# Second context attention of a perceiver block: keys and values as three rounded products, values laid down by head parity, one more division on ScalarE

## The chip, the cores and the metric

The kernel runs on one NeuronCore of one Trainium2 chip. The metric is the device time of the whole program in microseconds (us); a median of three executions is given. The engines are named as in the profile: PE (TensorE, matmuls), PEld (its weight loads), DVE (VectorE), ACT (ScalarE), POOL (GpSimd), SP (SyncE, which issues the DMAs). A line such as L1515 is a line of the kernel before.

## What is computed

Two layers over `x` (8 batches, 64 tokens, 256 features) with a context `ctx` (8 batches, 256 tokens, 256 features). Layer 0: a post-norm block (a self attention over one token, a cross attention to the context, a ReLU feed-forward), a retention, and a feed-forward whose second expert has perturbed weights. Layer 1: a cross attention to the context with 16 heads of 16 features and a mask, a self attention with 16 heads of 64, and a mixture of 8 experts. The change lies in layer 1's cross attention, the "second attention":

```python
# L1_xattn: N_HEADS, N_UNITS = (16, 256), D_K = 16; per batch of 64 tokens and 256 context tokens
q = x @ Wq + bq;  k = ctx @ Wk + bk;  v = ctx @ Wv + bv          # by head
p = softmax(q @ k.T / 4 + where(mask == 0, -1e9, 0))
x = x + concat_heads(p @ v) @ Wo + bo
```

The perturbed weights of layer 0 need the values at given ranks of `|W1|` and `|W2|` (each 1024 x 256) and of the biases:

```python
a = abs(w); s = sort(a.ravel()); thr_bot = s[k - 1]; thr_top = s[n - k]
w = w + 0.8 * w * where(a >= thr_top, -1, where(a <= thr_bot, 1, 0))
```

## The kernel before

One program, with an instruction list of its own for each engine, written out by hand; semaphores join them. Each PSUM result has a name (`("dK", b)`, `("dS", b, s)`), and the order of the names in `job_order` gives each of them one of the eight banks in turn, so that a result can only be written when the one eight names earlier has been read.

**Search.** The ranks are found by 31 steps of a search over bits (two keys of 16 bits), each step a closed ring: DVE turns the totals into a new candidate (`next_bit`: L1509, L1515, L1520), ACT counts one row of keys with a Sign over 128x2048 (L1112), DVE compares three rows (L1572), PE counts those (L574) and sums over partitions (L580, the name `tot`). Other work is laid between the steps, in a fixed order. The last four steps stand beside the first expert's output product (L604) and the router's softmax: on ACT, between two Signs, stands the softmax's exponential (L1302), and DVE waits for that exponential ahead of the following `next_bit`. When the last step is done, DVE perturbs W1 and W2 (`perturb`, L1616 to L1619), and only then can PE run the second expert.

**Second attention.** It begins when the second expert is done, and handles the 8 batches in a pipeline two batches deep (`second_attention` on each engine). Two heads stand side by side on the partitions: `pair_diagonal` (POOL, L2172) lays the queries down twice, once with the odd and once with the even heads zero, so that one matmul over 32 partitions gives the scores of two heads. The four score tiles of a batch are s = 0 to 3. In a batch:
- PE: scores (`scores_pair`, L702), transposes of the last batch's probabilities (L624), keys of the next batch (L543, from `CTX` and `d_wk`, fp32), outputs of the batch before the last (`pv`, L716), values (L590, from `CTX` and `d_wv`, fp32).
- DVE: mask and row maximum (`masked`, L1714, L1719), copies of the transposes out of PSUM (L1735), reciprocals of the sums (`invert`, L1728), outputs (`attended`, L1652 twice and L1655: even and odd heads are picked out with a mask of ones and zeros). In the first three batches DVE also adds a bias to X and rounds two weights for the next stage.
- ACT: exponentials (L1132), copies of keys (L1104) and values (L1101) into `KQV`, and the second half of the division by the sums for s = 1 and 3 (`scale_last`, L1164).
- POOL: the rest of the division (`scale`, L2181: two halves for s = 0 and 2, one for s = 1 and 3), the diagonal queries, and eight subtractions for the next stage (`low_part`, L2200).

`pv` multiplies a head's 16 value columns, beside those of its neighbour, with the probabilities of both heads, 128 columns wide; of the 32 x 128 result only half is wanted, and `attended` selects it.

**Three-product matmuls.** Later stages already use `split_matmul` (L562): each operand is held as a high part, rounded to fp32r, and a low part, the rest; three fp32r matmuls (high by high, high by low, low by high) stand for one fp32 matmul.

Of the kernel before, what the change touches and what calls it, by code (L numbers as in the profile page):

```python
# [267 lines left out]
def _build(nc, A, out, ctx):  # L268
# [17 lines left out]
    def region(stack, suffix, dt):  # L286
        def one(name, *shape):
# [7 lines left out]
                one("KQV", 4096))  # L295
    with ExitStack() as earlier:
        FV, FK, BIG, RB, RC, CTX, KQV = region(earlier, "", F32)
    FVr, FKr, BIGr, RBr, RCr, CTXr, KQVr = region(ctx, "_r", F32R)
# [4 lines left out]
    RA = sb("RA", [P, 7168])  # L303
# [63 lines left out]
    QP = KQV[:, 2048:2560].rearrange("p (b c g n) -> p b c g n", b=2, c=2, g=2)  # L367
# [8 lines left out]
    d_wq, d_wk, d_wv, d_wo = (part(RA, 512 * i, 2, 256) for i in range(4))  # L376
    d_mask = part(RB, 0, NB, SK)

# [83 lines left out]
    def _(sp):  # L462
# [36 lines left out]
        load(d_wk, "xk_w")  # L499
        load(d_wv, "xv_w")  # L500
# [21 lines left out]
    def _(pe):  # L522
# [62 lines left out]
        def values(p, wv, i):  # L585
# [6 lines left out]
            ins.then_inc(filled((p + "V", i)), 1)  # L592

# [90 lines left out]
        def second_attention():  # L684

            def turned_pair(b, s0):
                for s in (s0, s0 + 1):
                    pe.wait_ge(S("d_scaled"), 4 * b + s + 1)
                    if s > s0:
                        pe.wait_ge(S("d_scaled_act"), 2 * b + s // 2 + 1)  # L690
# [16 lines left out]
            def pv(b):  # L707
# [4 lines left out]
                for c in range(2):  # L712
                    for kc in range(2):
                        for s in range(4):
                            j = 4 * c + s
                            ins = pe.matmul(ps[32 * s:32 * s + 32, c * P:(c + 1) * P],  # L716
                                            VB[:, b % 2, kc, 32 * j:32 * j + 32],
                                            d_turned[b % 2][:, s, c * 256 + kc * P:c * 256 + (kc + 1) * P],
                                            start=(kc == 0), stop=(kc == 1))
                ins.then_inc(filled(("dO", b)), 1)  # L720

            for i in range(NB + 2):
                for s0 in (0, 2):
# [4 lines left out]
                    if s0 == 0 and i + 1 < NB:  # L728
                        keys("d", d_wk, i + 1)
                    if s0 == 0 and i > 1:  # L730
                        pv(i - 2)
                    if s0 == 2 and i < NB:
                        values("d", d_wv, i)
# [168 lines left out]
        loaded("xq_w", "xk_w", "xv_w")  # L902
        written(pe, ("dT", 0))
        fm(("dq", 0), d_wq, 0, FT, half[0])
        keys("d", d_wk, 0)
# [172 lines left out]
    def _(act):  # L1078
# [49 lines left out]

        def exponentials(b, n_s, s, src, r):
# [37 lines left out]
        def second_attention():  # L1167
            for b in range(NB):
                for s in range(4):
# [8 lines left out]
                    if s == 3:  # L1178
                        values_of("d", b)
# [115 lines left out]
        for f in range(1, 4):  # L1295
            gelu(0, 1, f)
        for g in range(NH):
# [109 lines left out]
    def _(dve):  # L1407
# [3 lines left out]
        scratch = KQV[:, 2048:4096]  # L1411
# [229 lines left out]
        def attended_first(b):  # L1641
            ps = finished(dve, ("aO", b))[:, 0:2 * SQ].rearrange("p (c n) -> p c n", c=2)
            bias = cols[:, COL_AT["cv_b"]:COL_AT["cv_b"] + 2]
            dve.tensor_tensor(FT[:, :, b * SQ:(b + 1) * SQ], ps, each(bias, SQ), ALU.add)\
               .then_inc(taken(("aO", b)), 1)

        def attended(p, b, even, vb):
            ps = finished(dve, (p + "O", b)).rearrange("p (c g n) -> p c g n", c=4, g=2)
            tok = slice(b * SQ, (b + 1) * SQ)

            for c in range(2):
                ins = dve.tensor_scalar(FT[:, c, tok], ps[:, c, 0, :], hmask[:, even:even + 1], col(vb, c),  # L1652
                                        ALU.mult, ALU.add)
            link(ins)
            ins = dve.scalar_tensor_tensor(out=FT[:, :, tok], in0=ps[:, 0:2, 1, :],  # L1655
                                           scalar=hmask[:, even + 1:even + 2], in1=FT[:, :, tok],
                                           op0=ALU.mult, op1=ALU.add)
            ins.then_inc(taken((p + "O", b)), 1)

        def first_attention():  # L1660
# [16 lines left out]
            for i in range(NB + 1):  # L1677
# [21 lines left out]
                if i > 0:  # L1699
                    attended_first(i - 1)  # L1700
# [613 lines left out]
```

## Time and profile before

| | |
|---|---|
| median of 3 runs | 564.0 us (563.44 to 568.64) |
| the profiled execution | 563.88 us, of which the span of the profile 562.0 us |
| busy, share of the span | PE 90%, DVE 74%, ACT 51%, POOL 21% |
| chain that ended last | PE 73%, DVE 18%, ACT 5%, issue 3% |
| last four steps of the search | candidates ready at 256.28, 263.11, 268.44 and 273.70 us; perturbing begins at 279.88 us |
| second attention | first scores at 318.29 us, the chain is PE alone from there to 376.94 us; last output product from 389.13 us |
| its first two products of keys or values on the chain | 1.92 us each, at 319.35 and 322.34 us |
| expert weights (`RA<-in_fw`) | first two issues at 313.45 us, 4.9 us to landing in the median |
| mean granted clock of PE | 0.961 of full speed |

The three runs agree but for one. The profiled execution is 1.88 us longer than its span, and times of the profile below are us from the start of the span. In a timeline row the columns are start, duration, engine, line, operation, output<-inputs, shapes, count; a bracket gives the idle time of the engine ahead of it and what ended it. PE's rows of fp32 products count two records for each matmul.

### The profile page before, as it was taken

To read this page: it belongs to the slowest core of one execution; us is meant where nothing else is said; L and a number is where in the kernel's file an instruction comes from. 1 tells how busy PE (TensorE), PEld (TensorE's weight loads), DVE (VectorE), ACT (ScalarE), POOL (GpSimd) and SP (SyncE) were. 2 spreads that over 40 slices of the span, in tenths; PEclk is the share of its full clock that TensorE was granted. 3 is DMA by queue.
4 is the path that set the end of the run, shared out by engine and by line. 5 is a ranking of instruction groups with operands and counts; after the bars stand their busy time and mean duration, and the time that the engine had idled before them with its cause. 6 is when DMAs were issued, how large, how long until landed. Compare 5 with 4: busy or idle time off the path is not lost.

```text
span 562.0 us, 12724 instructions
## 1 busy us (share of the span) xinstructions
PE 507.3 (90%) x5050; PEld 430.2 (77%) x5050; DVE 418.7 (74%) x1166; ACT 288.7 (51%) x588; POOL 117.7 (21%) x130
## 2 busy tenths in 40 slices
PE   4869988699899986999989999997799979999997
PEld 4748877588785765878878777776789879999897
DVE  3787898968784586555698499997897986874562
ACT  2346675642425766476432377773334345955650
POOL 0126744430001010000000289995000000000000
PEclk9969999879899988888999999999999999999999
DMA  8960000000020000400000730000020002242001
GB/s 271 418 241 3 1 3 2 3 1 1 1 76 1 1 1 2 97 1 1 3 1 1 305 145 1 2 1 2 2 77 1 2 2 76 76 150 76 0 2 39
DMA packets 8395, 29.36 MB, mean 52 GB/s; under 512 B 1808, under 2 KB 3472, under 8 KB 6032
## 3 DMA queue, kind: packets, MB, share of 16 engines
q1 hardware_dynamic: 8336, 28.55, 14.0%
q8 instruction: 41, 0.67, 0.5%
q14 instruction: 18, 0.15, 0.1%
HBM read 28.02 MB, written 0.52 MB: 51 GB/s over the span
## 4 chain that ended last, share of the span: by engine, by line
PE 73%; DVE 18%; ACT 5%; issue 3%; DMA 0%; SPq 0%; DVEq 0%; ACTq 0%
PE psum L562 22%; PE psum L543 16%; PE psum L604 7%; PE psum L590 5%; DVE RC L1572 5%; PE psum L574 4%; PE psum L624 3%; PE psum L553 3%; PE psum L702 3%; PE psum L777 2%; ACT RC L1112 1%; PE psum L534 1%; PE psum L716 1%; PE psum L580 1%; DVE PR L1995 1%
## 5 line engine op out<-in xcount | busy, mean ns | idle before, releaser
L1112 ACT ACTIVATE RC<-BIG,nbias 128x2048 bf16<-128x2048 uint16 x31 | 62.0, 2000 | 24.8 <-DVE nbias L1520 21.8
L1572 DVE TENSOR_SCALAR RC<-BIG,cand 128x2048 bf16<-128x2048 uint16 x93 | 67.6, 782 | 0.0
L574 PEld LDWEIGHTS psum<-onesb,RC 128*128 128x128 bf16 x1488 | 43.3, 96 | 13.8 <-issue 5.9
L574 PE MATMUL psum<-onesb,RC 128*128 128x1 bf16 x1488 | 45.6, 164 | 5.5 <-DVE RC L1572 3.9
L2181 POOL TENSOR_SCALAR PR<-PR,rinv 128x256 f32<-128x256 f32 x48 | 46.6, 984 | 11.8 <-DVE rinv L1728 11.6
L2153 POOL TENSOR_SCALAR PR<-PR,rinv 128x256 f32<-128x256 f32 x32 | 38.6, 1224 | 41.4 <-DVE rinv L1674 41.4
L1132 ACT ACTIVATE PR<-PR,nmx 128x256 f32<-128x256 f32 x64 | 32.0, 500 | 19.4 <-DVE nmx L1719 19.3
L543 PE MATMUL psum<-FT,RC 128*128 128x256 f32 x128 | 31.7, 402 | 3.6 <-DVE RC L1619 2.2
L543 PE MATMUL psum<-CTX,RA 128*128 128x256 f32 x128 | 32.7, 401 | 0.0
L543 PE MATMUL psum<-FT,RA 128*128 128x256 f32 x112 | 29.1, 415 | 2.8 <-ACT FT L1101 2.8
L1094 ACT ACTIVATE lnv<-mv,eps 128x2 f32<-128x2 f32 x20 | 5.9, 293 | 50.1 <-DVE mv L1425 46.3
L604 PE MATMUL psum<-RC,BIG 128*128 128x256 f32 x128 | 31.3, 398 | 0.0
L543 PEld LDWEIGHTS psum<-FT,RC 128*128 128x128 f32 x128 | 24.5, 197 | 8.8 <-DVE RC L1619 3.6
L590 PE MATMUL psum<-RA,CTX 128*128 128x256 f32 x128 | 30.7, 383 | 0.0
L624 PE MATMUL psum<-ident,PR 128*128 128x128 f32 x192 | 29.1, 288 | 0.3 <-POOL PR L2181 0.2
L2172 POOL TENSOR_TENSOR KQV<-FV,hmask 128x128 f32<-128x128 f32 x16 | 6.1, 405 | 110.7 <-DVE FV L1795 110.7
L1714 DVE CUSTOM_DVE_ANT_0 PR<-psum,RB,rany 128x256 f32<-128x256 f32 x64 | 28.4, 480 | 1.1 <-PE psum L624 0.9
L543 PEld LDWEIGHTS psum<-FT,RA 128*128 128x128 f32 x112 | 22.8, 210 | 7.2 <-ACT FT L1101 4.0
L624 PEld LDWEIGHTS psum<-ident,PR 128*128 128x128 f32 x192 | 21.3, 145 | 8.4 <-issue 5.0
L604 PEld LDWEIGHTS psum<-RC,BIG 128*128 128x128 f32 x128 | 24.7, 199 | 3.2
L543 PEld LDWEIGHTS psum<-CTX,RA 128*128 128x128 f32 x128 | 24.4, 199 | 3.3 <-issue 0.3
L590 PEld LDWEIGHTS psum<-RA,CTX 128*128 128x128 f32 x128 | 24.1, 193 | 3.4 <-issue 0.3
(278 smaller groups left out, 1259.4 us busy)
## 6 DMA issues: line engine op xcount, KB each, us to landing
RA<-in_fw SPq DMA_DIRECT2D x8, 1024.0 KB, 4.9
RC<-in_ffn_w SPq DMA_DIRECT2D x2, 1024.0 KB, 11.6
RA<-in_lin_w SPq DMA_DIRECT2D x2, 1024.0 KB, 18.4
CTX<-in_ctx SPq DMA_DIRECT2D x1, 1792.0 KB, 16.2
rows<-in_rows SPq DMA_DIRECT2D x1, 1674.0 KB, 6.9
RB<-in_mask SPq DMA_DIRECT2D x2, 512.0 KB, 6.4
RC<-in_eq_w SPq DMA_DIRECT2D x1, 1024.0 KB, 4.7
RC<-in_ek_w SPq DMA_DIRECT2D x1, 1024.0 KB, 7.0
```

The source lines that it names most:

```text
L543: ins = pe.matmul(ps[:, c, :], w[:, k, (c0 + c) * P:(c0 + c + 1) * P], src[:, k, tok], start=(k == 0), stop=(k == 1))
L562: ins = pe.matmul(dst, lhs(a), rhs(b), start=(first and n == 0), stop=(last and n == 2))
L574: ins = pe.matmul(ps[:, q:q + 1], smask[:, q, i * P:(i + 1) * P], onesb[:], start=(i == 0), stop=(i == 15))
L590: ins = pe.matmul(ps[:, kt, :], CTX[:, k, at:at + P], wv[:, k, :], start=(k == 0), stop=(k == 1))
L604: ins = pe.matmul(ps[:, j, :], hid[:, k, at:at + P], w2[:, k, :], start=(k == 0), stop=(k == 2 * n_f - 1))
L624: ins = pe.transpose(ps[:, i * P:(i + 1) * P], src[:, i * P:(i + 1) * P], ident[:])
L1112: act.activation(smask[:, 0, :], KEY[:, 0, :], ACT.Sign, bias=nbias[:], accum_out=signs[:])\
L1132: ins = act.activation(PR[:, r, pr * 256:(pr + 1) * 256], src[:, pr * 256:(pr + 1) * 256], ACT.Exp, bias=nmx[:, b % 2, j:j + 1], accum_out ...
L1572: dve.tensor_scalar(smask[:, q, :], key(q, phase), cand[:, q:q + 1], None, ALU.is_lt)\
L1714: ins = dve.tensor_tensor_reduce(PR[:, s, pr * 256:(pr + 1) * 256], ps[:, pr, :], d_mask[:, b, :], rany[:, b:b + 1], -3.0e38, ALU.add, ALU ...
L2153: ins = pool.tensor_scalar(at, at, rinv[:, b % 2, 2 * s + pr:2 * s + pr + 1], None, ALU.mult)
L2181: ins = pool.tensor_scalar(at, at, rinv[:, b % 2, 2 * s + pr:2 * s + pr + 1], None, ALU.mult)
```

## The change

Keys and values of the second attention become three-product matmuls. Their operands are split once, ahead: ACT rounds the weights (1024 columns) and the context (two pieces of 2048 columns) between the last four Signs of the search, and POOL subtracts the rounded part from the original, one instruction for each piece; POOL also sets the new value buffer to zero. The high context takes 4096 columns of `RA`, the low one replaces `CTX` in place. `RA` also holds the expert weights of the last stage; SP now issues their first loads behind the last values product.

Values are laid down twice for each batch (`d_values`), once with the odd heads zero and once with the even heads zero, by two ACT instructions instead of one. `pv` then adds four products (two context tiles, two parities) of 64 columns each in PSUM instead of two of 128, and the result needs no selection: `attended` is one DVE instruction, the one the first attention already used. ACT takes over POOL's second half of the division for s = 2 as well. `QP` and the scratch area of the perturbing move inside `KQV`.

```diff
+    d_ctx = [part(RAr, 2048, 2, NB * SK), CTXr]
+    d_kv_raw, d_kv = RA[:, 512:1536], [RAr[:, 6144:7168], RAr[:, 512:1536]]
+    d_wk, d_wv = ([part(w, 512 * i, 2, 256) for w in d_kv] for i in range(2))
...
+        finished(sp, ("dV", NB - 1))
         for e in range(NE):
...
+        def split_keys(i):
+            pe.wait_ge(S("d_w_low"), 1)
+            pe.wait_ge(S("d_ctx_low"), 1 + i // 4)
+            ps = claim(pe, ("dK", i)).rearrange("p (c n) -> p c n", c=2)
+            tok = slice(i * SK, (i + 1) * SK)
+            for c in range(2):
+                for k in range(2):
+                    ins = split_matmul(ps[:, c, :], lambda a: d_wk[a][:, k, c * P:(c + 1) * P],
+                                       lambda b: d_ctx[b][:, k, tok], k == 0, k == 1)
+            ins.then_inc(filled(("dK", i)), 1)
...
                 for c in range(2):
-                    for kc in range(2):
+                    for n, (kc, g) in enumerate(((0, 0), (0, 1), (1, 0), (1, 1))):
                         for s in range(4):
                             j = 4 * c + s
-                            ins = pe.matmul(ps[32 * s:32 * s + 32, c * P:(c + 1) * P],
-                                            VB[:, b % 2, kc, 32 * j:32 * j + 32],
-                                            d_turned[b % 2][:, s, c * 256 + kc * P:c * 256 + (kc + 1) * P],
-                                            start=(kc == 0), stop=(kc == 1))
+                            at = c * 256 + kc * P + g * SQ
+                            ins = pe.matmul(ps[32 * s:32 * s + 32, c * SQ:(c + 1) * SQ],
+                                            d_values[:, b % 2, g, kc, 32 * j:32 * j + 32],
+                                            d_turned[b % 2][:, s, at:at + SQ],
+                                            start=(n == 0), stop=(n == 3))
...
-                        values_of("d", b)
+                        values_by_parity(b)
+                        scale_last(b, 2)
                         scale_last(b, 3)
...
         search()
-        search()
+        act.wait_ge(S("ld_xk_w"), 16)
+        act.wait_ge(S("ld_xv_w"), 16)
+        act.activation(d_kv[0], d_kv_raw, ACT.Copy).then_inc(S("d_w_high"), 1)
+        search()
+        high_context(0)
         act.wait_ge(S("c_shifted"), 1)
         act.activation(lgt[:, :, 0:8], lgt[:, :, 0:8], ACT.Exp).then_inc(S("c_exp"), 1)
         search()
+        high_context(1)
         search()
...
-                for pr in range(2 - s % 2):
+                for pr in range(1 if s else 2):
...
+        written(pool, ("bwo", 1))
+        pool.memset(d_values, 0.0).then_inc(S("d_zeros"), 1)
+        pool.wait_ge(S("d_w_high"), 1)
+        pool.tensor_tensor(d_kv[1], d_kv_raw, d_kv[0], ALU.subtract).then_inc(S("d_w_low"), 1)
+        for i in range(2):
+            pool.wait_ge(S("d_ctx_high"), i + 1)
+            tok = slice(i * 4 * SK, (i + 1) * 4 * SK)
+            pool.tensor_tensor(d_ctx[1][:, :, tok], CTX[:, :, tok], d_ctx[0][:, :, tok], ALU.subtract)\
+                .then_inc(S("d_ctx_low"), 1)
         second_attention()
```

`high_context(i)` is one ACT copy of `CTX` into `d_ctx[0]` for four batches. `split_values` is the same as `split_keys` with the context as the stationary operand.

ACT, at the last four Signs of the search, before (RC<-BIG is the Sign, lgt the router's exponential):

```order
L1101 ACTIVATE FV<-psum 128x2x256 [waits bank0_full]
L1112 ACTIVATE RC,signs<-BIG,nbias 128x2048 [waits cand_ready] x2
L1302 ACT_TABLE_LOAD
L1302 ACTIVATE lgt<-lgt 128x4x8 [waits c_shifted]
L1112 ACTIVATE RC,signs<-BIG,nbias 128x2048 [waits cand_ready] x2
```

The same place after (its lines are those of the changed kernel; RA_r is the high part):

```order
L1127 ACTIVATE FV<-psum 128x2x256 [waits bank0_full]
L1138 ACTIVATE RC,signs<-BIG,nbias 128x2048 [waits cand_ready]
L1344 ACTIVATE RA_r<-RA 128x1024 [waits ld_xv_w,ld_xk_w]
L1138 ACTIVATE RC,signs<-BIG,nbias 128x2048 [waits cand_ready]
L1337 ACTIVATE RA_r<-CTX 128x2x1024
L1348 ACT_TABLE_LOAD
L1348 ACTIVATE lgt<-lgt 128x4x8 [waits c_shifted]
L1138 ACTIVATE RC,signs<-BIG,nbias 128x2048 [waits cand_ready]
L1337 ACTIVATE RA_r<-CTX 128x2x1024
L1138 ACTIVATE RC,signs<-BIG,nbias 128x2048 [waits cand_ready]
```

Three copies moved in between the Signs, one of them ahead of the router's exponential.

POOL, between the retention and the second attention, before (FK<-FK,Z belongs to the retention, KQV<-FV,hmask are the diagonal queries):

```order
L2213 TENSOR_TENSOR FK<-FK,Z 128x2x256 [waits bank5_free]
L2213 TENSOR_TENSOR FV<-FV,Y 128x2x256 [waits bank3_free]
L2213 TENSOR_TENSOR FK<-FK,Z 128x2x256 [waits bank1_free]
L2172 TENSOR_TENSOR KQV<-FV,hmask 128x128 [waits bank1_free]
L2172 TENSOR_TENSOR KQV<-FV,hmask 128x128 x3
```

And after:

```order
L2247 TENSOR_TENSOR FK<-FK,Z 128x2x256 [waits bank1_free]
L2250 MEMSET KQV 128x2048 [waits bank5_free]
L2252 TENSOR_TENSOR RA_r<-RA,RA_r 128x1024 [waits d_w_high]
L2256 TENSOR_TENSOR CTX_r<-CTX,RA_r 128x2x1024 [waits d_ctx_high] x2
L2206 TENSOR_TENSOR KQV<-FV,hmask 128x128 [waits bank1_free]
```

Four instructions stand where POOL had none: a memset and three long subtractions, each released by ACT's copy.

## Rows read from the trace of the kernel before

**Rows 1.** Chain that ended last, one batch: start, us, what.

```profile
353.16 1.01 PE psum L716 x32
...
356.26 1.73 PE psum L590 x8
...
361.81 1.01 PE psum L716 x32
```

**Rows 2.** Timeline of DVE over the same batch.

```profile
352.22 0.48 DVE L1714 CUSTOM_DVE_ANT_0 PR<-psum,RB,rany 128x256 f32<-128x256 f32 x1
...
355.69 0.58 DVE L1652 TENSOR_SCALAR FT<-psum,hmask,cols 128x64 f32<-128x64 f32 x2
...
356.31 0.35 DVE L1655 SCALAR_TENSOR_TENSOR FT<-psum,hmask,FT 128x128 f32<-128x128 f32 x1
...
360.10 0.48 DVE L1714 CUSTOM_DVE_ANT_0 PR<-psum,RB,rany 128x256 f32<-128x256 f32 x1
```

**Rows 3.** Groups by line, 335.88 to 370.45 (four batches): busy, mean ns, idle before.

```profile
L2181 POOL TENSOR_SCALAR PR<-PR,rinv 128x256 f32<-128x256 f32 x25 | 23.7, 960 | 1.7 <-DVE rinv L1728 1.6
L1132 ACT ACTIVATE PR<-PR,nmx 128x256 f32<-128x256 f32 x34 | 17.0, 500 | 9.6 <-DVE nmx L1719 9.6
```

**Rows 4.** Chain, next stage: three-product matmuls.

```profile
403.83 5.77 PE psum L562 x48
```

**Rows 5.** Chain, first attention: output product of 64 columns.

```profile
52.35 0.58 PE psum L637 x32
```

**Rows 6.** Timeline of DVE, first attention: outputs in one instruction.

```profile
53.54 0.27 DVE L1644 TENSOR_TENSOR FT<-psum,cols 128x128 f32<-128x128 f32 x1
```

**Rows 7.** Timelines of ACT and of DVE, last steps of the search.

```profile
265.22 1.28 ACT L1302 ACT_TABLE_LOAD   x1
266.52 0.23 ACT L1302 ACTIVATE lgt<-lgt 128x32 f32<-128x32 f32 x1
268.44 2.00 ACT L1112 ACTIVATE RC<-BIG,nbias 128x2048 bf16<-128x2048 uint16 x1 [1.69 <-DVE nbias L1520]
...
267.97 0.17 DVE L1509 TENSOR_TENSOR fewer<-psum,kleft 128x8 f32<-128x8 f32 x1 [0.43 <-PE psum L580]
268.17 0.17 DVE L1515 SCALAR_TENSOR_TENSOR cand<-fewer,cur 128x8 f32<-128x8 f32 x1
...
273.43 0.17 DVE L1515 SCALAR_TENSOR_TENSOR cand<-fewer,cur 128x8 f32<-128x8 f32 x1
```

**Rows 8.** Timelines of POOL and of DVE, where both work.

```profile
202.32 1.27 POOL L2213 TENSOR_TENSOR FK<-FK,Z 128x512 f32<-128x512 f32 x1 [4.65 <-DVE Z L1825]
202.94 0.67 DVE L1515 SCALAR_TENSOR_TENSOR cand<-fewer,cur 128x8 f32<-128x8 f32 x1
...
113.75 3.72 POOL L2208 COPY BIG<-RC 128x2048 uint16<-128x2048 uint16 x2
115.58 1.90 DVE L1520 SCALAR_TENSOR_TENSOR nbias<-fewer,nnext 128x1 f32<-128x1 f32 x1
```

**Rows 9.** Groups by line and shape, whole span.

```profile
L1353 ACT ACTIVATE CTX_r<-RA 128x2048 fp32r<-128x2048 f32 x3 | 5.7, 1916 | 7.5 <-PE psum L562 7.5
L2172 POOL TENSOR_TENSOR KQV<-FV,hmask 128x128 f32<-128x128 f32 x16 | 6.1, 405 | 110.7 <-DVE FV L1795 110.7
L2200 POOL TENSOR_TENSOR RC_r<-RC,BIG_r 128x512 fp32r<-128x512 f32 x4 | 5.1, 1274 | 0.0
```

**Rows 10.** Timeline of PE at the end of the retention.

```profile
212.68 3.72 PE L553 MATMUL psum<-RB,RA 128*128 128x256 f32 x16
...
221.36 1.09 PE L812 MATMUL psum<-ident,RA 128*128 128x128 f32 x4 [3.70 <-DVE RA L1862]
223.28 5.97 PE L553 MATMUL psum<-RB,RA 128*128 128x256 f32 x16 [0.83 <-issue]
```

**Rows 11.** Timelines of POOL and of DVE, last batch.

```profile
384.35 2.72 POOL L2181 TENSOR_SCALAR PR<-PR,rinv 128x256 f32<-128x256 f32 x3 [1.50 <-DVE rinv L1728]
387.39 1.28 DVE L1735 COPY BIG<-psum 128x512 f32<-128x512 f32 x2
```

More of the change, by code:

```diff
@@ L375, in _build @@
     c_w2 = [part(RC, 2048, 8, 256), part(RC, 6144, 8, 256)]
-    d_wq, d_wk, d_wv, d_wo = (part(RA, 512 * i, 2, 256) for i in range(4))
+    d_wq, d_raw_wk, d_raw_wv, d_wo = (part(RA, 512 * i, 2, 256) for i in range(4))
     d_mask = part(RB, 0, NB, SK)
+    d_ctx = [part(RAr, 2048, 2, NB * SK), CTXr]
+    d_kv_raw, d_kv = RA[:, 512:1536], [RAr[:, 6144:7168], RAr[:, 512:1536]]
+    d_wk, d_wv = ([part(w, 512 * i, 2, 256) for w in d_kv] for i in range(2))
     e_raw = [RC[:, 2048 * i:2048 * i + 2048] for i in range(4)]
@@ L498, in _ @@
         load(d_wq, "xq_w")
-        load(d_wk, "xk_w")
-        load(d_wv, "xv_w")
+        load(d_raw_wk, "xk_w")
+        load(d_raw_wv, "xv_w")
         load(d_wo, "xo_w")
@@ L592, in values, with split_values @@
             ins.then_inc(filled((p + "V", i)), 1)
+        def split_keys(i):
[8 more added lines that the diff above has]
+            ins.then_inc(filled(("dK", i)), 1)
+        def split_values(i):
+            ps = claim(pe, ("dV", i)).rearrange("p (c n) -> p c n", c=2)
+            for kt in range(2):
+                tok = slice(i * SK + kt * P, i * SK + (kt + 1) * P)
+                for k in range(2):
+                    ins = split_matmul(ps[:, kt, :], lambda a: d_ctx[a][:, k, tok],
+                                       lambda b: d_wv[b][:, k, :], k == 0, k == 1)
+            ins.then_inc(filled(("dV", i)), 1)
         def ffn_in(name, w1, h):
@@ L728, in second_attention @@
                     if s0 == 0 and i + 1 < NB:
-                        keys("d", d_wk, i + 1)
+                        split_keys(i + 1)
                     if s0 == 0 and i > 1:
@@ L732, in second_attention @@
                     if s0 == 2 and i < NB:
-                        values("d", d_wv, i)
+                        split_values(i)
         loaded("ident", "v_w")
@@ L901, in _ @@
         ffn_out("c1", "c2", 1, 1, 4, c_hid[1], c_w2[1], [(1, 4)], lambda: d_turned_input(0))
-        loaded("xq_w", "xk_w", "xv_w")
+        loaded("xq_w")
         written(pe, ("dT", 0))
         fm(("dq", 0), d_wq, 0, FT, half[0])
-        keys("d", d_wk, 0)
+        split_keys(0)
         d_turned_input(1)
@@ L1127, in values_of, with values_by_parity @@
             copy_fm((p + "V", b), VB[:, b % 2])
+        def values_by_parity(b):
+            if b >= 2:
+                finished(act, ("dO", b - 2))
+            else:
+                act.wait_ge(S("d_zeros"), 1)
+            ps = finished(act, ("dV", b)).rearrange("p (m g n) -> p m g n", g=2, n=16)
+            for g in range(2):
+                dst = d_values[:, b % 2, g].rearrange("p c (m g n) -> p (c m) g n", g=2, n=16)
+                ins = act.activation(dst[:, :, g, :], ps[:, :, g, :], ACT.Copy)
+            ins.then_inc(taken(("dV", b)), 1)
         def exponentials(b, n_s, s, src, r):
@@ L1639, in perturb_second, with attended @@
                 perturb(src, size, dst, spare, 1, "w2_perturbed")
-        def attended_first(b):
-            ps = finished(dve, ("aO", b))[:, 0:2 * SQ].rearrange("p (c n) -> p c n", c=2)
-            bias = cols[:, COL_AT["cv_b"]:COL_AT["cv_b"] + 2]
+        def attended(p, b, vb):
+            ps = finished(dve, (p + "O", b))[:, 0:2 * SQ].rearrange("p (c n) -> p c n", c=2)
+            bias = cols[:, COL_AT[vb]:COL_AT[vb] + 2]
             dve.tensor_tensor(FT[:, :, b * SQ:(b + 1) * SQ], ps, each(bias, SQ), ALU.add)\
[L1645 to L1658, printed above, removed]
+               .then_inc(taken((p + "O", b)), 1)
         def first_attention():
```

26 lines of the change are left out of this document (15 added, 11 removed).

## The prediction

> **What bounds the kernel now.** I read the chain of waits first, then the timelines of the two places that the diff touches, then the groups by line for the durations. In the second attention the chain is PE alone from 318.29 to 376.94: one batch after another takes 8.65 us (from 353.16 to 361.81), and the keys and the values take 1.73 us each of it, the output product 1.01 us [rows 1]. Three others are close behind. DVE needs 7.88 us for a batch when it has no rounding to do (352.22 to 360.10) and runs without a gap there, because it lags behind PE after its two roundings; 0.88 us of it is the selection of outputs (355.69 to 356.57, where the next instruction starts) [rows 2]. POOL's divisions take 23.7 us for 25, 0.95 each, with almost no waiting [rows 3]. ACT has room: it waited 9.6 us in four batches for DVE's maxima [rows 3]. So the second attention pays for a saving only as far as PE, DVE and POOL all get it, and here all three do.
>
> The other place is the end of the search, and there the chain is a closed ring: what is added to DVE's or ACT's part of it moves everything behind it, since the perturbing, the second expert and the second attention hang on its end. A step takes 5.26 us (L1515 at 268.17, then at 273.43) [rows 7]. PE and POOL do not hide anything in it; POOL is idle there.
>
> **The change part by part: second attention.** Keys: 12 fp32r matmuls of 256 columns in place of four fp32 ones. 48 such matmuls took 5.77 us, 0.120 each [rows 4], so 1.44 us against 1.73: 0.29 saved, and the same for the values. The output product becomes 32 matmuls of 64 columns, twice the first attention's 16, which took 0.58 us [rows 5]: 1.16 us against 1.01, 0.15 lost; between 1.01 (as many columns as before) and 1.16 I take the upper end, since that row has the same shape. PE's batch falls by 0.43 to 8.22 us. Up to the scores of the last batch that is about 13 key and value products at 0.29 less five output products at 0.15, 3.0 us, and up to 0.7 us more from the first two of them, which took 1.92 us: 3.0 to 3.7.
>
> By the Trainium skill (TensorE: Matmul & The Clock Gate, "Back-to-back issue gap") a warm matmul of 256 columns follows the last after 256 / 2.4 + 2.5 ns, 0.109 us, which would give 1.31 us for the keys and an estimate of some 2 us more over sixteen products; the trace's 0.120 decides, and DVE would take most of that saving back.
>
> DVE: the selection (0.88) becomes one instruction of 0.27 [rows 6], about 0.23 after overlap: 0.65 saved for a batch. It has five of them behind it before the last batch starts: 3.2 us, and the lag it had means that this, not PE's 3.7, is what counts: 3.3 us. POOL loses one of six divisions (0.95 a batch) and is no bound any more. ACT gains work: one division (0.5) and a second instruction for the values (0.3), 0.8 us against 2.4 us of waiting a batch [rows 3]; it stands ahead of the next batch's first exponential, whose result DVE wants only two copies later, so I cost it at nothing; without that cover it is up to 0.3 us in a batch, 2 us in all.
>
> In the last batch one more selection goes (0.65), and POOL's three divisions, which ended at 387.07 just ahead of the last copies (387.39) [rows 11], become two with ACT doing the rest: 0.4 us, less the 0.15 of the last output product. The second attention gains 3.3 + 0.65 + 0.4 - 0.15 = 4.2 us; bounds 2.2 (ACT's cover fails) and 5.5 (PE's own saving in full, and the tail). Expert weights are now loaded behind the last values product, some 10 us before the second attention ends, land in 4.9 us and are first wanted in the stage after: nothing.
>
> **The change part by part: the search.** The memset falls near 230 us, where DVE waits anyway: nothing. The copy of the weights (1 us) follows the Sign of the candidate of 256.28, and POOL's subtraction of 1024 columns (2.4 us) ends near 262, before DVE has the totals for the candidate of 263.11: nothing. The two pieces of the context do not fit.
>
> A copy of 128x2048 to fp32r takes 1.92 us on ACT [rows 9]. POOL's subtraction of 2048 columns is not in the trace; 128 columns take 0.405 and 512 take 1.274, 2.26 ns a column [rows 9], so 0.405 + 1920 x 0.00226 = 4.75 us, or four times 1.274, 5.1 us. I take 4.8. And while POOL reads and writes SBUF, DVE's small instructions with two operands from SBUF stand still: L1515, which takes 0.17 us, took 0.67 beside POOL's subtraction and ended at 203.61, when POOL's, begun at 202.32, was over at 203.59; and L1520 on one column took 1.90 us from 115.58, to the end of POOL's second copy at 117.47 [rows 8]. L1515 is in every step of the ring.
>
> The Trainium skill (SBUF — State Buffer, "Who interferes with whom") says the same as a rule: a VectorE instruction with two SBUF inputs and a GpSimd one that reads SBUF use one shared interface, and the second to issue waits until the first has finished. The two cases in the trace agree; none is as long as 4.8 us.
>
> First piece: ACT is free at 265.22 (where the table load stood) [rows 7], copies until 267.14, POOL subtracts until 271.95. The exponential ends 1.92 us later than at 266.75, at 268.67, and DVE's normalisation behind it, which also has two-operand instructions, stops until 271.95; then the rest of it, L1509 and L1515 follow, about 0.5 us: L1515 at 272.45 in place of 268.17, 4.3 us late. Second piece: the Sign starts with the new candidate and frees ACT 2.1 us later, copy 1.92, subtraction 4.8: POOL is done 8.85 us after the candidate. The next L1515 came 5.0 us after it (268.44 to 273.43) [rows 7]: 3.85 us late. Together 8.1 us; with 5.1 for a subtraction 8.7, with 4.5 it would be 7.5. PE, which idles meanwhile, has nothing to move into the hole, as its queue is in order.
>
> **Sum.** 563.9 + 8.1 - 4.2 = 567.8 us, against the profiled execution's own 563.88; the median of the runs, 564.0, is the same within 0.1. A measurement of this kernel cannot tell less than about 1%, 5.6 us, from no change, so this is "within 1%", on the slow side.
>
> **Rivals.**
>
> 1. *The clock falls in the hole.* PE idled 3.70 us before 221.36, and then 16 matmuls that had taken 3.72 us took 5.97 [rows 10]. Here it should idle 3 to 4 us in each of the two holes (the 4.3 and 3.85 us above, less what its queue still holds). Behind the first, slow matmuls cost nothing, as the second blocking covers them. Behind the second they stand on the path: 1.5 to 2.3 us, 569.3 to 570.1; if ACT's cover also fails, 571 to 572. This is the case that ends more than 1% slower; it decides from 1.8 us of slow clock behind the second piece.
> 2. *No blocking for a whole long instruction.* If POOL lets DVE in between, the subtractions are hidden. What is left is the copy ahead of the exponential: it ends at 268.67, DVE's normalisation takes until 269.4, and L1509 stood at 267.97 after 0.43 of waiting [rows 7]: 1.4 us. 561.1, or up to 562 with some slowing. Against it speak both pairs of rows 8.
> 3. *Only one of the two pieces blocks*, because the order of POOL's start and L1515 is other than I think (the second has 0.9 us in hand): 564.
> 4. *The change does not shorten the second attention.* If ACT, between values and the next exponential, becomes what DVE waits for in each batch, 2 us are left of 4.2: 570.
> 5. *The second attention gains 6 us or more and rival 2 holds*: 559 or less. It needs DVE to have been waiting where the timeline shows no gap.
>
> **How the numbers follow.** Forecast (566.3 to 569.3) 0.46; rival 1 0.17; rival 4 0.05; rival 3 0.12; rival 2 0.15; rival 5 0.05. The predicted time is the forecast's, 567.8. The range 561.3 to 570.8 takes in rivals 2 and 3 for the most part and the nearer half of rivals 1 and 4. Slower by over 1% (above 569.6): most of rivals 1 and 4 and a little of the forecast, 0.22. Faster by over 1% (below 558.4): 0.04. Within 1%: 0.74.
>
> **What would show it.** In the profile after: ACT's two copies of 1.9 us between the last Signs; POOL's subtractions of 4.8 us each; L1515's successor taking 3 us or more twice, or DVE's normalisation of the router doing so; perturbing from 288 in place of 279.88; the first scores 8 us later; keys and values 1.44 us each in a batch of 8.2; the time from the first scores to the last output product 4.2 us shorter than the 70.8 before. It is wrong if POOL's subtractions and DVE's small instructions overlap freely, if a subtraction takes far from 4.8 us, or if the batch stays at 8.65.

## The result, and the profile after

The changed kernel takes 568.12 us (median of 20 runs, 566.42 to 574.95), the kernel before 566.15 us in the same comparison (563.21 to 572.52, 20 runs): a ratio of 1.006, 95% interval 1.0031 to 1.0089. Both kernels also have a slower state, and the ratio leaves out the runs in it, so it is not the quotient of the two medians. The change is clear of the interval but inside the prediction's bound of 1%: no change by that bound, on the slow side. The profiled execution of the changed kernel has a span of 565.2 us, 3.2 more than the 562.0 before.

The page of the changed kernel: busy time by engine, then the chain by engine.

```profile
PE 506.3 (90%) x5370; PEld 434.2 (77%) x5370; DVE 417.1 (74%) x1150; ACT 297.0 (53%) x607; POOL 123.6 (22%) x126
...
PE 68%; DVE 20%; ACT 7%; issue 4%; DMA 1%; SPq 0%; DVEq 0%; ACTq 0%
```

The totals say little: busy times hardly moved (DVE 418.7 before). Two places decide. First the end of the search, which [rows 7] show before. Timelines of the changed kernel, ACT first, then POOL, then DVE; the columns are start, duration, engine, line, operation, and in brackets the idle time before it with its releaser.

```profile
265.17 1.89 ACT L1337 ACTIVATE RA_r<-CTX 128x2048 fp32r<-128x2048 f32 x1
267.08 1.28 ACT L1348 ACT_TABLE_LOAD   x1
268.37 0.23 ACT L1348 ACTIVATE lgt<-lgt 128x32 f32<-128x32 f32 x1
...
267.14 4.50 POOL L2256 TENSOR_TENSOR CTX_r<-CTX,RA_r 128x2048 fp32r<-128x2048 f32 x1 [5.32 <-ACT RA_r L1337]
276.21 4.51 POOL L2256 TENSOR_TENSOR CTX_r<-CTX,RA_r 128x2048 fp32r<-128x2048 f32 x1 [4.57 <-ACT RA_r L1337]
...
269.16 2.50 DVE L1961 TENSOR_TENSOR sm<-lgt,sm 128x4 f32<-128x4 f32 x1
...
271.77 0.17 DVE L1556 TENSOR_TENSOR fewer<-psum,kleft 128x8 f32<-128x8 f32 x1
271.97 0.17 DVE L1562 SCALAR_TENSOR_TENSOR cand<-fewer,cur 128x8 f32<-128x8 f32 x1
...
278.95 0.17 DVE L1556 TENSOR_TENSOR fewer<-psum,kleft 128x8 f32<-128x8 f32 x1 [3.26 <-PE psum L585]
279.15 1.59 DVE L1562 SCALAR_TENSOR_TENSOR cand<-fewer,cur 128x8 f32<-128x8 f32 x1
```

A product of four elements a partition, L1961, takes 2.50 us, until POOL is done at 271.64; L1562 (the old L1515) takes 1.59 in place of 0.17, until POOL is done at 280.72. The steps from L1562 to L1562 are 9.08 (from 262.89) and 7.18 us where they were 5.33 and 5.26. Between them PE has a hole, then runs at half the clock, 1.2 GHz. Timeline of PE, and the same stretch in slices (PEclk is the granted clock, the third number from the end):

```profile
273.24 1.82 PE L579 MATMUL psum<-onesb,RC 128*128 128x1 bf16 x48 [3.50 <-DVE RC L1619]
274.92 3.76 PE L629 MATMUL psum<-RC,BIG 128*128 128x256 f32 x8
...
281.85 1.79 PE L579 MATMUL psum<-onesb,RC 128*128 128x1 bf16 x48 [0.92 <-DVE RC L1619]
283.50 1.97 PE L629 MATMUL psum<-RC,BIG 128*128 128x256 f32 x8
```

```profile
core 0: us, PE busy (x) PEld busy (x) DVE busy (x) ACT busy (x) POOL busy (x), PEclk, DMA share, GB/s
...
274.00:276.00 2.00, 1.93 (x34) 1.66 (x32) 1.65 (x8) 2.00 (x3) 0.00 (x0) 0.50 0.04 8
276.00:278.00 2.00, 2.00 (x6) 1.60 (x5) 0.00 (x0) 0.13 (x1) 1.79 (x1) 0.50 0.01 4
```

The perturbing starts at 287.03 in place of 279.88: the search has lost 7.15 us.

The second place is the second attention. Its first scores start at 325.44 (318.29 before, again 7.15). The chain there, start, duration, what:

```profile
325.44 1.07 PE psum L727 x7
...
333.17 1.22 DVE X L1787
...
335.53 1.10 ACT PR L1169 x5
...
337.67 0.72 ACT KQV L1130 x2
...
338.49 1.13 PE psum L727 x8
...
340.74 1.42 PE psum L567 x12
342.16 1.03 PE psum L742 x64
...
350.32 1.03 PE psum L742 x64
...
358.64 1.03 PE psum L742 x64
...
391.95 1.10 PE psum L742 x64
```

A product for keys or values takes 1.42 (1.73 in [rows 1]), the output product 1.03, a batch 8.16 and 8.32 us in the two that stand here and 8.07 and 8.05 in the next two, against 8.65. Ahead of that, up to 338.49, the chain runs through DVE (here its bias for X) and ACT's exponentials and copies, where before it was PE alone; PE waits there once, 0.39 us, for ACT's copy of keys. The first output product therefore starts 16.72 us after the first scores in place of 17.59: 0.87 gained, while the five products for keys and values ahead of it alone are 1.9 shorter. From the first scores to the last output product it is 66.51 us; before it was 70.84 (318.29 to 389.13). So the stage has gained 4.33 us, and 7.15 less 4.33 is 2.82, what is still missing when the last output product starts (391.95 against 389.13). The remaining 0.4 of the 3.2 is lost in small parts behind it, and no run shows why. The expert weights, whose first load SP now issues at 386.01 in place of 313.45, are not the reason: a load lands in 4.8 us in the median, and the chain has no wait for one behind that point.

### The profile page after: what moved, and what is told of

It reads as the page before. It is cut to its first block, busy times and chain, and to the rows that moved or that the text cites. A ratio compares the mean times of both kernels' runs of the same rounds, so it can differ in the third digit from the quotient of the medians.

```text
span 565.2 us, 13373 instructions
## 1 busy us (share of the span) xinstructions
PE 506.3 (90%) x5370; PEld 434.2 (77%) x5370; DVE 417.1 (74%) x1150; ACT 297.0 (53%) x607; POOL 123.6 (22%) x126
## 4 chain that ended last, share of the span: by engine, by line
PE 68%; DVE 20%; ACT 7%; issue 4%; DMA 1%; SPq 0%; DVEq 0%; ACTq 0%
PE psum L567 24%; PE psum L548 13%; PE psum L629 7%; DVE RC L1619 4%; PE psum L579 3%; PE psum L649 3%; PE psum L558 3%; PE psum L595 3%; PE psum L727 2%; ACT RC L1138 2%; PE psum L803 2%; DVE PR L1748 1%; PE psum L742 1%; PE psum L539 1%; DVE PR L2029 1%
## 5 line engine op out<-in xcount | busy, mean ns | idle before, releaser
L2187 POOL TENSOR_SCALAR PR<-PR,rinv 128x256 f32<-128x256 f32 x32 | 38.6, 1224 | 41.5 <-DVE rinv L1708 41.5
L2215 POOL TENSOR_SCALAR PR<-PR,rinv 128x256 f32<-128x256 f32 x40 | 38.4, 971 | 14.3 <-DVE rinv L1762 14.3
L629 PE MATMUL psum<-RC,BIG 128*128 128x256 f32 x128 | 33.3, 416 | 0.0
L629 PEld LDWEIGHTS psum<-RC,BIG 128*128 128x128 f32 x128 | 26.0, 210 | 3.6
L567 PE MATMUL psum<-RA_r 128*128 128x256 f32 x128 | 26.0, 294 | 0.0
L567 PE MATMUL psum<-RB_r,BIG_r 128*128 128x256 f32 x160 | 24.2, 284 | 1.8 <-DVE BIG_r L2062 1.8
L2114 DVE TENSOR_TENSOR BIG_r<-RC,BIG_r 128x512 fp32r<-128x512 f32 x32 | 20.5, 688 | 6.3 <-ACT BIG_r L1447 6.1
L567 PEld LDWEIGHTS psum<-RB_r,BIG_r 128*128 128x128 f32 x160 | 22.0, 191 | 2.5 <-issue 2.3
L585 PEld LDWEIGHTS psum<-cnt,onesf 128*128 128x128 f32 x62 | 11.9, 214 | 15.5 <-issue 14.2
```

Source lines behind the costliest of these rows:

```text
L567: ins = pe.matmul(dst, lhs(a), rhs(b), start=(first and n == 0), stop=(last and n == 2))
L629: ins = pe.matmul(ps[:, j, :], hid[:, k, at:at + P], w2[:, k, :], start=(k == 0), stop=(k == 2 * n_f - 1))
L2114: dve.tensor_tensor(f_hid[e % 2][1][:, f, :], f_act[e % 2][:, f, :], f_hid[e % 2][0][:, f, :], ALU.subtract).then_inc(S("f_low"), 1)
L2187: ins = pool.tensor_scalar(at, at, rinv[:, b % 2, 2 * s + pr:2 * s + pr + 1], None, ALU.mult)
L2215: ins = pool.tensor_scalar(at, at, rinv[:, b % 2, 2 * s + pr:2 * s + pr + 1], None, ALU.mult)
```

## The experiments

All were compared with runs of the kernel before on the same chip. The first four runs share one set of them (median 567.94 us, 29 runs), the last four share another (566.03, 35 runs). The granted clock over the whole span differs from run to run in every kernel, and the span with it: the kernel before spans 560.8 to 562.2 us at a clock of 0.960 to 0.961, 563.6 to 564.5 at 0.955 and 570.0 to 571.0 at 0.936 to 0.937. Where this covers what an edit does, I read the stage in question and not the span.

**1. POOL's two context subtractions cut to 16 columns each.** What is left is ScalarE's copy. PE reads the high context in all three products (that part of the edit is not shown here), so this kernel leaves out the low part of the context.

```diff
-            tok = slice(i * 4 * SK, (i + 1) * 4 * SK)
+            tok = slice(i * 4 * SK, i * 4 * SK + 8)
```

> From the changed kernel; POOL's two context subtractions are cut from 2048 columns to 16 each (8 tokens), and PE reads the high context in all three products, so the keys and values lack the low part of the context. All of ACT's copies stay where they are. Theory (POOL's long subtraction holds DVE's two-operand instructions): the second hole goes wholly, the first shrinks to what ACT's copy ahead of the router's exponential costs, 1.4 us; perturbing begins near 281.3 us instead of 287.0 and the span is 559.5 us. Rival A (ACT's copies between the Signs are what costs): nothing changes, 565.2. Rival B (the slow clock costs by itself): the clock does not fall as there is no hole, same as the theory, so the row of L1562 (1.59 us) has to tell: 0.17 by the theory.

Measured: 566.84 us, ratio 1.0012 (0.9982 to 1.0043); span 565.1 at a clock of 0.945. DVE's timeline:

```profile
264.45 0.17 DVE L1562 SCALAR_TENSOR_TENSOR cand<-fewer,cur 128x8 f32<-128x8 f32 x1
...
270.19 0.19 DVE L1957 TENSOR_REDUCE sm<-lgt 128x4 f32<-128x32 f32 x1 [2.48 <-ACT lgt L1348]
...
270.71 0.16 DVE L1961 TENSOR_TENSOR sm<-lgt,sm 128x4 f32<-128x4 f32 x1
...
271.18 0.17 DVE L1562 SCALAR_TENSOR_TENSOR cand<-fewer,cur 128x8 f32<-128x8 f32 x1
...
277.78 0.17 DVE L1556 TENSOR_TENSOR fewer<-psum,kleft 128x8 f32<-128x8 f32 x1 [2.87 <-PE psum L585]
277.98 0.17 DVE L1562 SCALAR_TENSOR_TENSOR cand<-fewer,cur 128x8 f32<-128x8 f32 x1
```

And PE's:

```profile
272.46 1.81 PE L579 MATMUL psum<-onesb,RC 128*128 128x1 bf16 x48 [1.16 <-DVE RC L1619]
274.12 3.49 PE L629 MATMUL psum<-RC,BIG 128*128 128x256 f32 x8
```

Neither of the two is held any more; L1961 is back at 0.16 and L1562 at 0.17. But the steps are 6.73 and 6.80 us, not 5.3, and the search is 2.95 us longer from 264.45 to the perturbing at 284.44 (before, 17.04 from 262.84). The first 1.4 is the copy alone: the exponential comes later, DVE waits 2.48 us for it in place of 0.68, and the search's next totals are queued behind the normalisation. The second 1.5 is the clock: PE idled 1.16 us before 272.46, the clock was 0.50 of full speed in the slice from 274 to 276, and the four matmuls of L629 (eight records) took 3.49 us in place of 1.97. The expectation had the 1.4 but no fall of the clock, and missed by this 1.5. Of the 7.1 us that the changed kernel loses in these steps, the long subtractions are then 4.2, and the copy with the slow clock behind it 2.95. That the hole brought the clock down is likely, since experiment 4, without a hole there, kept full speed; but its length alone does not decide, as the clock stayed at full speed behind holes of 1.67 us (before 281.94, in the kernel before) and 1.31 us (before 271.89, in experiment 8). The rest of the miss is not the edit's: L1562 was already 1.6 us late at 264.45, behind a clock of 0.86 from 60 to 120 us (0.91 in the profile of before), and from 400 to 440 us the clock was 0.96 where it was 1.00.

**2. Each subtraction in four pieces of 512 columns.**

```diff
-            pool.tensor_tensor(d_ctx[1][:, :, tok], CTX[:, :, tok], d_ctx[0][:, :, tok], ALU.subtract)\
-                .then_inc(S("d_ctx_low"), 1)
+            for b in range(4 * i, 4 * i + 4):
+                tok = slice(b * SK, (b + 1) * SK)
+                ins = pool.tensor_tensor(d_ctx[1][:, :, tok], CTX[:, :, tok], d_ctx[0][:, :, tok], ALU.subtract)
+            ins.then_inc(S("d_ctx_low"), 1)
```

> From the changed kernel; each of POOL's two context subtractions is cut into four of 512 columns, back to back. Theory with a lock taken anew for each instruction in turn: DVE waits for the end of one piece only, but POOL's next piece starts before DVE's next two-operand instruction, so the normalisation's two, L1562 and L1567 each wait for another piece: little is won, 0 to 1 us, span 564.2 to 565.2. Rival (short pieces let DVE through): the waits fall from 2.5 and 1.6 us to under 1.2 and 0.5, and 2 to 3 us are won, 562 to 563.

Measured: 569.03 us, ratio 1.0056 (1.0019 to 1.0093). Timeline of DVE:

```profile
274.68 0.49 DVE L1961 TENSOR_TENSOR sm<-lgt,sm 128x4 f32<-128x4 f32 x1
...
275.48 0.92 DVE L1562 SCALAR_TENSOR_TENSOR cand<-fewer,cur 128x8 f32<-128x8 f32 x1
...
276.50 1.15 DVE L1617 TENSOR_TENSOR below<-bkey,cand 128x32 f32<-128x32 uint16 x1
```

DVE gets in between two pieces, and is held again at its next instruction with two operands. One wait of 2.3 us becomes several of 0.3 to 1.0. From 268.41 to the perturbing at 291.45 the search is 6.0 us longer than before, in place of 7.1, and the ratio, 1.0056, is that of the changed kernel, 1.006, within the noise. Pieces do not hide it.

**3. The copy behind the exponential.**

```diff
-        high_context(0)
         act.wait_ge(S("c_shifted"), 1)
         act.activation(lgt[:, :, 0:8], lgt[:, :, 0:8], ACT.Exp).then_inc(S("c_exp"), 1)
+        high_context(0)
```

> From the changed kernel; the first context copy stands behind the router's exponential instead of ahead of it. The exponential is back at 266.5 us, L1562 at 268.2. POOL's first subtraction then starts near 268.7, beside the three comparisons (TENSOR_SCALAR on 16-bit data, one operand). Theory 1 (only two-operand instructions are held): the comparisons pass; the second subtraction follows from 273.2 to 277.7 and holds L1562: about 4 us late in all, perturbing from 284, span 562. Theory 2 (the comparisons are held as well): the second and third comparison wait for a subtraction each, 8 to 9 us late in all, perturbing from 288 to 289, span 566 to 567.

Measured: 571.64 us, ratio 1.0131 (1.0068 to 1.0194). POOL's timeline, then DVE's:

```profile
267.72 9.95 POOL L2256 TENSOR_TENSOR CTX_r<-CTX,RA_r 128x2048 fp32r<-128x2048 f32 x2 [6.86 <-ACT RA_r L1337]
...
267.06 0.17 DVE L1556 TENSOR_TENSOR fewer<-psum,kleft 128x8 f32<-128x8 f32 x1 [0.43 <-PE psum L585]
267.26 0.17 DVE L1562 SCALAR_TENSOR_TENSOR cand<-fewer,cur 128x8 f32<-128x8 f32 x1
...
267.64 10.57 DVE L1619 TENSOR_SCALAR RC<-BIG,cand 128x2048 bf16<-128x2048 uint16 x3
```

The totals again come after 0.43 us of waiting, as before the change, so the copy's 1.4 us of experiment 1 was its place ahead of the exponential. But now the three comparisons of 2048 columns take 10.57 us in place of 2.07, until both subtractions are over. PE counts after each comparison: it gets the first in time and waits 4.21 and 4.31 us for the second and the third. The comparisons have one SBUF input; I had only seen two-operand instructions held [rows 8]. The step from 267.26 lasts 15.2 us, 8.5 of its 9.9 us too many in the comparisons and 1.4 in slow matmuls behind them (L629 takes 3.40 us). Theory 2 had the place right, 8 to 9 us, and again not the clock. The Trainium skill (SBUF — State Buffer, "Who interferes with whom") counts such a `tensor_scalar` among those that may lock the interface shared with GpSimd, in a mode that uses both ports; this timeline agrees.

**4. VectorE subtracts, in pauses of the search; ScalarE's copies are spread over earlier gaps.**

```diff
+        search()
+        low_context(0)
+        search()
+        search()
+        dve.tensor_tensor(d_kv[1], d_kv_raw, d_kv[0], ALU.subtract).then_inc(S("d_w_low"), 1)
...
+        low_context(1)
```

> From the changed kernel; DVE makes the three subtractions itself, in pauses of the search where it waits for PE (first context piece behind 241.9 us, weights behind 248.7, second piece behind 259.4), and ACT's copies move to its own pauses ahead of these. POOL keeps the memset. Theory: a subtraction takes DVE 2.3 us in a pause of 3.3, so no step is late; perturbing begins at 279.9 to 280.2 us, the second attention keeps its 4.3 us, span 558.0, ratio to the kernel before 0.993. Rival A (ACT's copies cost): 560 or more. Rival (DVE's own work in the pauses spills into the steps): 0.5 to 1.5 us more, 558.5 to 559.5.

Measured: 561.71 us (558.93 to 567.09, 12 runs), ratio 0.9942 (0.9899 to 0.9984); span 557.9. Timeline of DVE:

```profile
242.07 2.28 DVE L1948 TENSOR_TENSOR CTX_r<-CTX,RA_r 128x2048 fp32r<-128x2048 f32 x1
...
260.42 2.29 DVE L1948 TENSOR_TENSOR CTX_r<-CTX,RA_r 128x2048 fp32r<-128x2048 f32 x1 [0.87 <-ACT RA_r L1320]
262.82 0.17 DVE L1558 TENSOR_TENSOR fewer<-psum,kleft 128x8 f32<-128x8 f32 x1
```

The work is the same, but it takes DVE 2.3 us instead of holding it for up to 4.5, and it lies where DVE waited for PE. The perturbing starts at 280.07, 0.2 us later than before, and the second attention takes 66.52 us (318.47 to 384.99), as in the changed kernel (66.51). This version beats both: at a clock of 0.960 it spans 556.7 to 557.9, the kernel before 561.0 to 561.6.

**5. Only the second half of the change**: keys and values in fp32 as before, without any preparation; values by parity, outputs in one instruction, ScalarE's third division kept.

```diff
-                        split_keys(i + 1)
+                        keys("d", d_raw_wk, i + 1)
...
-                        split_values(i)
+                        values("d", d_raw_wv, i)
```

> The second attention with only half of the change: keys and values stay the four fp32 products each (1.73 us each), no copies and no subtractions for them anywhere; kept are the values by parity, outputs in one instruction, and ScalarE's third division. Measure: from the first scores to the last output product, 70.8 us before and 66.5 in the changed kernel and in the run with VectorE's subtractions. Theory (PE's queue is the bound of the loop, VectorE second): a batch becomes 8.65 + 0.02 = 8.67 us and the loop gains nothing from VectorE's 0.65; only the tail gains, about 1.2: 69.6 us, span near 560.9 and 1.1 us under before at the same clock. Rival (VectorE is the bound of the loop because it lags): the 0.65 a batch comes through without PE's help, 3.3 us more: 66.5 us, span near 557.8. The search keeps its 5.3 us steps in both (perturbing at 279.9).

Measured: 567.26 us, ratio 1.0006 (0.9968 to 1.0043). Its chain in the loop is PE without a gap:

```profile
341.54 1.03 PE psum L742 x64
...
344.66 1.73 PE psum L595 x8
...
350.20 1.03 PE psum L742 x64
```

8.66 us a batch; DVE idles 2.9 us for PE in four of them. From the first scores to the last output product it is 69.51 us (324.12 to 393.63): 1.33 gained, the theory's 1.2 and not the rival's 4.3. In the runs at a clock of 0.953 to 0.954 it spans 562.8 to 563.9, at 0.955 the kernel before 563.6 to 564.5.

**6. Only the first half**: experiment 4 with the output product, the selection, the values and the divisions of before.

```diff
-                        attended("d", i - 2, "xv_b")
+                        attended_pair("d", i - 2, 14, "xv_b")
...
-                for pr in range(1 if s else 2):
+                for pr in range(2 - s % 2):
```

> The other half: keys and values in three fp32r products (1.42 us each) with VectorE preparing the context, but the output product, the selection by two instructions, the values and ScalarE's divisions as before. Theory (PE and VectorE are close together: VectorE worked 50.2 of 53 us of the loop before): PE's saving of 0.6 a batch is taken back by VectorE but for what it had idle, up to 2.8 us in the loop; nothing in the tail. I expect 1 to 2.5 us: 68.3 to 69.8 us from the first scores to the last output product, span 559.7 to 561.2. Rival (PE alone is the bound): the whole 3.3 us: 67.5 or less, span 558.9. Rival (POOL's divisions are the bound, 49.2 of 53 us): 70.5, span 561.7.

Measured: 563.57 us, ratio 0.9962 (0.9925 to 0.9999). The stage takes 69.76 us (321.91 to 391.67): 1.08 gained, at the low end of what I expected. Here the chain is DVE; its groups over four batches (busy, mean ns, idle before) have less than 1 us of idle time together, and none ahead of the comparison with the mask:

```profile
L1761 DVE CUSTOM_DVE_ANT_0 PR<-psum,RB,rany 128x256 f32<-128x256 f32 x35 | 15.5, 480 | 0.0
```

**7. Experiment 4 with POOL dividing six halves a batch again, ScalarE two.**

```diff
-                        scale_last(b, 2)
...
-                for pr in range(1 if s else 2):
+                for pr in range(2 - s % 2):
```

> The version with VectorE's subtractions, but ScalarE again divides two halves a batch and POOL six. Theory (POOL had 49.2 us of work in 53, so at a batch of 8.1 us it has just no slack, and its last division stands ahead of the tail): 0.4 us in the tail and up to 1 us in the loop: 67.0 to 68 us from the first scores to the last output product in place of 66.5, span 558.3 to 559.4. Rival (the division is moved for nothing, since ScalarE's second half costs VectorE its maxima): equal or faster, 66.5 or less, span 557.9 or less.

Measured: 566.94 us, ratio 1.0027 (0.9987 to 1.0066). POOL's group over four batches, then PE in the first batches and at the end of the last:

```profile
L2230 POOL TENSOR_SCALAR PR<-PR,rinv 128x256 f32<-128x256 f32 x26 | 24.6, 958 | 0.1
```

```profile
334.04 0.66 PE L649 MATMUL psum<-ident,PR 128*128 128x128 f32 x4 [0.86 <-POOL PR L2230]
...
389.96 0.72 PE L742 MATMUL psum<-BIG,KQV 128*32 128x64 f32 x35 [1.09 <-DVE BIG L1770]
392.84 1.07 PE L742 MATMUL psum<-BIG,KQV 128*32 128x64 f32 x29 [2.16 <-issue]
```

POOL no longer waits (0.1 us, against 2.6 in the changed kernel), and from the first scores (322.65) to the start of the last output product it takes 67.31 us, 0.79 more than in experiment 4, within 0.5 to 1.5 as the theory had it. But the three batches from the second to the fifth output product take the same in both (24.44 and 24.45 us): 0.51 is lost ahead of them, where PE waits 0.86 us for a division, and 0.29 behind them. What nobody expected stands behind: in the middle of that product PE stops for 2.16 us and waits for nothing that the profile shows. At like clocks its spans (561.1 and 562.1 at 0.957) lie as far above experiment 4's (559.1 to 560.1 at 0.954, 556.7 to 557.9 at 0.960) as the 0.79 and the stop together, so it is probably in every run; its cause stays open.

**8. Experiment 4's copies, but POOL subtracts.** Nothing is added to DVE's program or to ScalarE's in the last steps.

```diff
-        low_context(0)
...
-        low_context(1)
...
+        for i in range(2):
+            pool.wait_ge(S("d_ctx_high"), i + 1)
+            pool.tensor_tensor(d_ctx[1][:, :, tok], CTX[:, :, tok], d_ctx[0][:, :, tok], ALU.subtract)\
+                .then_inc(S("d_ctx_low"), 1)
```

> The version with VectorE's subtractions, its copies of ScalarE at the same places (none in the last steps of the search), but POOL subtracts. It tells blocking from the copy: here nothing is added to VectorE's or ScalarE's program at all. Theory (VectorE's instructions with two SBUF operands stand still while POOL subtracts, 4.5 us for 2048 columns and 2.34 for 1024): the first piece starts near 235.8 and holds VectorE for about 4.3 us of its 4.5, the weights near 245.3 for about 2.1, the second piece near 260.4 for 1.9 us behind the 2.6 that VectorE idles there. Perturbing starts at about 288 in place of 280.07, span 565 to 567, with 1.5 us more if the clock falls behind one of the holes. Rival (what cost time was ScalarE's copy ahead of the exponential, and the subtraction overlaps): perturbing at 280, span 558 or less.

Measured: 570.74 us, ratio 1.0073 (1.0035 to 1.0111); span 567.3. Timeline of POOL's first piece, then of DVE:

```profile
235.55 4.50 POOL L2256 TENSOR_TENSOR CTX_r<-CTX,RA_r 128x2048 fp32r<-128x2048 f32 x1 [3.82 <-ACT RA_r L1320]
...
235.59 4.49 DVE L1564 SCALAR_TENSOR_TENSOR cand<-fewer,cur 128x8 f32<-128x8 f32 x1
...
248.79 2.08 DVE L1564 SCALAR_TENSOR_TENSOR cand<-fewer,cur 128x8 f32<-128x8 f32 x1
...
268.82 1.96 DVE L1564 SCALAR_TENSOR_TENSOR cand<-fewer,cur 128x8 f32<-128x8 f32 x1
```

An instruction of 0.17 us is held for 4.3, 1.9 and 1.8 us, each to the end of a subtraction. The perturbing starts at 287.65, 7.6 us later than in experiment 4, as the theory had it. Against experiment 4 only the engine that subtracts has changed, and with it the moments at which it does, so this shows that the holding, with the slow matmuls behind it, costs as much as the search lost in the changed kernel.

## Why the prediction was right

It said 567.8 us from a sum of 563.9 + 8.1 - 4.2; the median is 568.12. That these two meet within 0.3 us is luck in part: the sum stands on the three runs before, with a median of 564.0, while the median of the 20 runs beside the changed kernel is 566.15. Against the profiled executions it said 3.9 us more, and 3.2 were measured. The mechanism is the one described, two places with opposite signs, but not every step of it held. Step by step:

**The first piece**, 4.3 us predicted, 3.75 measured (9.08 against 5.33). The mechanism is the one described: copy, table load and exponential later, the normalisation held to the end of the subtraction. The mis-sized term is the subtraction: 4.50 us, not the 4.8 taken from a line through 128 and 512 columns [rows 9]. The Trainium skill (GPSIMD Engine Reference, "Elementwise — side-by-side cycle accounting") lists 4497 ns for a GpSimd `tensor_tensor` addition of 2048 fp32 columns, and the trace of this subtraction agrees. The tail behind it was 0.33 us, not 0.5. Experiments 1, 3 and 8 show the parts: about 1.4 us would be lost by the copy alone, and holding brings it to 3.75.

**The second piece**, 3.85 predicted, 3.34 measured (the next L1562 starts 7.18 us after 271.97, plus its holding of 1.42, against 5.26): L1562 ends at 280.74 with POOL's subtraction at 280.72, 8.75 us after the candidate of 271.97, where 8.85 was said. What one sees in the trace is 1.9 us of slow clock and then 1.42 of holding (1.59 less 0.17). The slow matmuls are covered by the second holding, as rival 1 said of the first hole. The sign that was named, 3 us or more twice in L1515's successor or in the normalisation, did not come: it was 2.50 and 1.59, as both instructions came up only in the middle of a subtraction.

**Rival 1**, the clock falling behind the second piece, did not occur. The prediction counted on two holes of 3 to 4 us; there was only one (3.50), since the slow matmuls themselves filled most of the second: PE idled 0.92 us, and the clock stayed at full speed after 281. (The 16 matmuls of [rows 10] are 16 records, so eight matmuls.) **Rival 2**, no holding, fell with experiment 8, yet its 1.4 us for the copy alone is what experiment 1 showed in its first step. What it had not in it is the slow clock behind even that small hole, another 1.5.

**The weights' subtraction** was costed at nothing, and in the profiled execution it was: L1950 started at 258.54 and POOL at 259.48. In experiment 1, where things stood 1.6 us later, L1950 took 2.04 us in place of 0.19; it cost nothing there either, as DVE then waited 1.95 us for PE anyway. That cover was thinner than the prediction knew.

**The second attention**, 4.2 predicted, 4.33 measured. Keys and values 1.42, predicted 1.44. The output product 1.03, where I had taken the upper end, 1.16; the lower, 1.01, was nearer, as the 32 short matmuls (64 records) take 0.032 us each here, where the 16 of [rows 5] take 0.036. Up to the scores of the last batch the gain is 3.05 (318.29 to 378.37 before, 325.44 to 382.47 after), predicted 3.3; in the last batch 1.28, predicted 0.9. The 3.3 came from DVE's five selections, as the engine that counts in the loop, and that step does not hold: from 338.49 to 377.46 the chain is PE alone, and DVE's comparisons with the mask wait 0.7 us for PE over four batches. By the rows after, PE's own saving up to there would be some 4.6 us (an estimate: 14 products at 0.31, two of them 0.19 more, less six output products at 0.02), more than the 3.0 to 3.7 predicted; DVE and ACT take part of it back in the first two batches, ahead of the loop. That 3.05 lies so near 3.3 is partly two errors that cancel. That ScalarE's added work stays covered holds: in four batches it still idled 4.8 us, nearly all of it waiting for DVE's maxima.

That the halves are no gain by themselves was argued, and experiments 5 and 6 show it: 1.33 and 1.08 us alone, 4.33 together. With only DVE relieved, PE's 8.66 us rule; with only PE relieved, DVE has hardly any idle time; with both relieved but not POOL (experiment 7), 0.8 us go back at the two ends of the stage.

So the gain in the second attention was all there, and the end of the search gave it back with 2.8 us to spare. Experiment 4 keeps the one without the other.

## What to carry to other kernels

A GpSimd instruction can cost the other engines too: beside a ring of small VectorE steps, a subtraction with two SBUF inputs held VectorE to its end, as far as VectorE was not waiting anyway, in small two-operand steps and in wide one-operand comparisons alike. Price preparatory work by where it stands as well as by how long it takes: with ScalarE's copies in the same places, the three subtractions delayed the perturbing by 7.8 us on GpSimd (experiment 8) and by 0.2 us on VectorE, in gaps in which it waits for TensorE (experiment 4). When three engines are within a few per cent of one another, an edit that relieves one gains much less than its own saving until the others are relieved as well (here 1.33 and 1.08 us alone, 4.33 together), so judge such edits together and by the length of the stage.

## What the hardware showed that was not expected

- Three 128x2048 comparisons (one SBUF operand) took 10.57 us in place of 2.07 beside two subtractions of POOL (experiment 3), and the subtractions 4.97 each in place of 4.50. Both sides lose, GpSimd 0.95 us in all and VectorE 8.5.
- A hole of 1.16 us in TensorE's work (experiment 1) was followed by a stretch at half clock, in which four matmuls took 3.49 us in place of 1.97; holes of 1.31 us (experiment 8) and 1.67 us (kernel before) were not.
- The mean clock over the span differs between runs of one kernel from 0.936 to 0.961, and the span differs with it by 10 us (kernel before: 560.8 to 571.0), more than the whole change.
- TensorE stopped for 2.16 us inside a run of 32 matmuls (64 records) for no recorded reason (experiment 7).
